# Four attention blocks on eight cores: a new order of the jobs, and another rule for placing unused TensorE products

## What was changed

The functions that issue instructions are not touched: `plan()` alone changes. The table of durations and the offsets in `AHEAD` are other numbers, the list scheduler becomes a function `schedule()` of its own, and the unused products are no longer counted while jobs are picked but afterwards, in `keep_warm()`. A few dependencies of the model change as well, such as `("begun", before)`, which lets a job follow the first stage of another.

```diff
 SLACK = 0.13
-MODE_SWITCH = 0.1
+MODE_SWITCH = 0.095
-FILLER = 0.11
-FILLED_SHARE = 0.85
-FILLED_FROM = 0.4
-ACTIVE = 0.7
-PADDED = 0.6
-STRETCH = 3.4
-FILLED_IF_IDLE = 0.15
-TABLE_STAY = 1.537736602613047e+18
+TABLE_STAY = 5000.0
+AFTER = {"PE": 0.203, "ACT": 0.15, "DVE": 0.135, "POOL": 0.06, "SP": 0.07}
+SELF_WAIT = {"ACT": 0.13, "DVE": 0.115, "POOL": 0.05}
+FILLER = 0.107
+WINDOW = 3.42
+DENSITY = 0.46
+ALL_FILLED_UNTIL = 7.0
 def array_share(job):
-    return 0.25 if job[0] in ("sel", "nm") else 1.0
+    return {"sel": 0.25, "nm": 0.25, "turn": 0.45, "out": 0.45, "pt": 0.45, "col": 0.2, "ctxT": 0.4, "own": 0.45, "wqT": 0.45,
+            "vc": 0.7}.get(job[0], 0.25 if job[0] == "PV" and job[2] == "B" else 0.96)
 AHEAD = {
-    ("PV", 1, 0, 0): -7, ("PV", 1, 0, 1): -554, ("PV", 1, 1, None): -648, ("PV", 2, 0, None): -105,
...
+    ("PV", 0, 0, None): 0.5, ("PV", 0, 1, None): 7.5, ("PV", 1, 0, 1): -3424.5, ("PV", 1, 1, None): -10200.8,
...
     def act(n, count=1, columns=0):
-        return ("ACT", count * (0.14 + 0.095 * columns + n / 1215))
+        return ("ACT", count * (0.062 + 0.095 * columns + n / 1200))
     def dve(n, count=1):
-        return ("DVE", count * (0.1 + n / 960))
+        return ("DVE", count * (0.073 + n / 960))
...
-            add(("turn", 11, t), "R", [mm(P, 0.55), act(P)], outs[SELF])
+            add(("turn", 11, t), "R", [("PE", 0.18), act(P)], outs[SELF])
...
-                gap = start - (clock[e] if early else max(clock[e], free[unit]))
-                if gap > (FILLED_FROM if sum(r[1] for r in recent) > ACTIVE * STRETCH else FILLED_IF_IDLE):
-                    n = int(gap / FILLER / 2 + 0.5) if start < COLD_UNTIL else int(max(1.0, FILLED_SHARE * (gap - 0.1) / FILLER))
-                    fillers[j] = n, PAIRED[0] if early else unit
-                    recent.append((start, n * FILLER))
-                elif start - clock[e] > FILLED_IF_IDLE and free[unit] >= there \
-                        and sum(r[1] for r in recent) < ACTIVE * STRETCH:
-                    fillers[j] = int(max(1.0, PADDED * (start - clock[e]) / FILLER)), unit
-                    recent.append((start, fillers[j][0] * FILLER))
+def keep_warm(jobs, order, banks, starts):
...
+    def area(a, b):
+        total = sum(share * max(0.0, min(b, s + c) - max(a, s)) for s, c, share in spans)
+        return total + sum(n * FILLER * max(0.0, min(b, z) - max(a, s)) / (z - s) for s, z, _, _, _, n in gaps if n)
+    for gap in gaps:
+        if gap[1] < ALL_FILLED_UNTIL:
+            gap[5] = gap[2]
+    at = BEGIN["PE"] + WINDOW
+    while at < clock:
+        while area(at - WINDOW, at) < DENSITY * WINDOW:
+            options = [g for g in gaps if g[5] < g[2] and at - WINDOW < g[0] and g[0] < at]
+            if not options:
+                break
+            max(options, key=lambda g: (g[2] - g[5], g[0]))[5] += 1
+        at += 0.2
+    return {job: (n, unit) for _, _, _, job, unit, n in gaps if n}
```

More of the change, by code:

```diff
@@ L202 @@
[L202 to L206, removed]
@@ L212 @@
[L212 to L216, removed]
@@ new lines @@
+    ("Sd", "m", 1): 477.25, ("acc", 0, 0, None): -959.25, ("acc", 0, 1, None): -45, ("acc", 1, 0, 0): -605.5,
+    ("acc", 1, 0, 1): 303.5, ("acc", 1, 1, None): -274.25, ("acc", 2, 0, None): -765.25, ("att", 0): 22.5,
+    ("att", 1): 597, ("att", 2): -48, ("att", 3): -108, ("bias", "b2", 0): 413.5, ("bias", "b2", 2): -236,
[3 rows of a table added]
+    ("bias", "m", 1): 143.5, ("col",): 670.25, ("colx",): -193.5, ("ctxT",): -140.5, ("ffn", 0, 0): -303.5,
+    ("ffn", 0, 1): 188.5, ("ffn", 0, 2): -119.75, ("ffn", 0, 3): -15, ("ffn", 1, 0): 8.5, ("ffn", 1, 1): -207.75,
@@ new lines @@
+    ("ffn", 1, 2): -2516.5, ("ffn", 1, 3): -12, ("gate", 0): -35.75, ("gate", 1): -450.75, ("gate", 2): 62.75,
+    ("gate", 3): 3.5, ("h1", 1): 182.25, ("h2", 0): -102, ("h2", 1): 55.75, ("hat", 0, 0): 167.25, ("hat", 0, 2): -65,
+    ("hat", 0, 3): -15, ("hat", 1, 0): -4, ("hat", 1, 1): 5799.25, ("hat", 1, 2): 141.75, ("hat", 1, 3): -3789.75,
+    ("hat", 10, 0): 444.25, ("hat", 10, 1): -69, ("hat", 2, 0): -16, ("hat", 2, 1): -198.25, ("hat", 2, 2): -16.25,
+    ("hat", 3, 0): -433, ("hat", 3, 1): 24.5, ("hat", 3, 2): -3095.25, ("hat", 3, 3): 88.75, ("hat", 4, 0): 18.25,
@@ new lines @@
+    ("hat", 4, 1): -2459.5, ("hat", 4, 2): 137, ("hat", 4, 3): 112.75, ("hat", 5, 1): -91.25, ("hat", 5, 2): -52,
+    ("hat", 5, 3): 47.25, ("hat", 6, 0): 1458.25, ("hat", 6, 1): -226.25, ("hat", 7, 0): -26.25, ("hat", 8, 0): 0.5,
+    ("hat", 8, 1): 26.5, ("hat", 9, 0): 153, ("hid", 0): -2245.25, ("hid", 2): 92.25, ("hid", 3): -572.75,
[3 rows of a table added]
+    ("lin", 2): 55.75, ("load", "bc0"): 370.75, ("load", "ctx"): -863.5, ("load", "mask"): -57,
+    ("load", "rows"): -0.5, ("load", "w0"): 216, ("load", "x0"): 13.75, ("load", "x1"): -0.25, ("mask",): 278.5,
@@ new lines @@
+    ("mid", "k", 0, 0): 2.25, ("mid", "k", 0, 1): -513, ("mid", "k", 1, 0): -3, ("mid", "kc", 0): 30.25,
+    ("mid", "kc", 1): 16.5, ("mid", "q", 0, 0): 3.25, ("mid", "q", 0, 1): 6.5, ("mid", "q", 1, 0): -58,
+    ("mid", "q", 2, 0): 31, ("mid", "q", 2, 1): -1.25, ("mom", 0, 0): 3050.5, ("mom", 0, 1): 631.75,
+    ("mom", 0, 2): 48, ("mom", 0, 3): 19.75, ("mom", 1, 0): 531.5, ("mom", 1, 1): 1.5, ("mom", 1, 2): 118.25,
+    ("mom", 1, 3): -340, ("mom", 10, 0): -516.5, ("mom", 10, 1): -353, ("mom", 2, 1): 34.25, ("mom", 2, 2): 7,
@@ new lines @@
+    ("mom", 2, 3): 42, ("mom", 3, 0): -1.25, ("mom", 3, 1): -398, ("mom", 3, 2): -116, ("mom", 3, 3): 7.5,
+    ("mom", 4, 1): 15.25, ("mom", 4, 2): -208.5, ("mom", 5, 0): 531.75, ("mom", 5, 3): 17, ("mom", 6, 1): 10.75,
+    ("mom", 7, 0): -1.25, ("mom", 7, 1): -29, ("mom", 8, 0): -515.5, ("mom", 8, 1): 71.5, ("mom", 9, 0): 125.5,
+    ("mom", 9, 1): 0.25, ("nm", 0, 0, None): 6.75, ("nm", 0, 1, None): -8, ("nm", 1, 0, 0): -6,
+    ("nm", 1, 0, 1): 1072.75, ("nm", 1, 1, None): -2.75, ("nm", 2, 0, None): -2094.25, ("nm", 2, 1, None): -76.5,
@@ new lines @@
+    ("nma", 10): -39, ("nma", 11): 17.25, ("nma", 8): 15.75, ("nma", 9): -502.75, ("ones", "k", 0, 1): -138,
+    ("ones", "kc", 1): 60.75, ("out", 0, 0, None): 706.75, ("out", 0, 1, None): -15, ("out", 1, 0, 0): 1030.5,
+    ("out", 1, 0, 1): 220.25, ("out", 1, 1, None): -1268.25, ("out", 2, 0, None): -9.25, ("out", 2, 1, None): 61.75,
[4 rows of a table added]
+    ("qzero", 1): 99, ("qzero", 3): 17.75, ("qzero", 4): 242, ("rstd", 0, 0): 3.75, ("rstd", 0, 1): 36,
+    ("rstd", 0, 2): -5.5, ("rstd", 0, 3): -60.25, ("rstd", 1, 0): 588.5, ("rstd", 1, 2): 48, ("rstd", 1, 3): 596,
@@ new lines @@
+    ("rstd", 10, 0): 326.5, ("rstd", 10, 1): 719.75, ("rstd", 2, 0): -25.75, ("rstd", 2, 1): 1.5,
+    ("rstd", 2, 2): -156.5, ("rstd", 2, 3): 43.25, ("rstd", 3, 0): -434, ("rstd", 3, 1): 216.25,
+    ("rstd", 3, 2): 642.5, ("rstd", 3, 3): -463, ("rstd", 4, 0): -104.25, ("rstd", 4, 1): 319.5,
+    ("rstd", 4, 2): 221.75, ("rstd", 5, 0): -334.5, ("rstd", 5, 1): 15.75, ("rstd", 5, 2): 186.25,
+    ("rstd", 5, 3): 112.5, ("rstd", 6, 0): -303.5, ("rstd", 6, 1): 27, ("rstd", 7, 0): 14.5, ("rstd", 7, 1): 773.25,
@@ new lines @@
+    ("rstd", 8, 0): 10.75, ("rstd", 8, 1): 36.5, ("rstd", 9, 0): -3, ("rstd", 9, 1): -10, ("scale", 12): -662.25,
+    ("scale", 13): -664.25, ("scale", 14): -716.75, ("scale", 15): -64.75, ("scl", 1, 0): -25.25, ("scl", 1, 2): -2.5,
+    ("scl", 1, 3): -94.75, ("scl", 10, 0): -4, ("scl", 10, 1): -22.5, ("scl", 6, 0): 621.5, ("scl", 6, 1): 6.75,
+    ("scl", 7, 0): -228.25, ("scl", 7, 1): 142.75, ("scl", 8, 0): -9.75, ("scl", 8, 1): -0.5, ("scl", 9, 0): 28.75,
+    ("sel", "k", 0, 0): 507.25, ("sel", "k", 1, 0): -3211.25, ("sel", "k", 1, 1): -0.75, ("sel", "kc", 0, 0): 7519,
@@ new lines @@
+    ("sel", "kc", 0, 2): -10696.8, ("sel", "kc", 0, 3): -1496.75, ("sel", "q", 0, 0): 23.75,
+    ("sel", "q", 1, 0): -281.5, ("sel", "q", 2, 1): -5, ("sels",): -6.25, ("split",): -3.25,
+    ("stk", "k", 0, 1): 652.75, ("stk", "kc", 1): -281, ("stk", "q", 0, 1): -78.75, ("stk", "q", 1, 1): -11,
+    ("stk", "q", 2, 0): 40.75, ("store", 0): 22.25, ("store", 1): -4.5, ("turn", 0, 0): 6.5, ("turn", 0, 1): 1020.5,
+    ("turn", 0, 2): 216.5, ("turn", 0, 3): 28, ("turn", 10, 0): 610.75, ("turn", 10, 1): 512, ("turn", 11, 0): -14.25,
@@ new lines @@
+    ("turn", 11, 1): 22.5, ("turn", 11, 3): -16.75, ("turn", 2, 0): 274.75, ("turn", 2, 1): -754.75,
+    ("turn", 2, 3): 358.5, ("turn", 3, 0): -603.5, ("turn", 3, 1): -13.75, ("turn", 3, 3): 9.5,
+    ("turn", 4, 0): 246.25, ("turn", 4, 1): -116.75, ("turn", 4, 2): 75.75, ("turn", 4, 3): 1.5,
+    ("turn", 5, 0): -83.75, ("turn", 5, 1): 55.25, ("turn", 5, 3): -61.5, ("turn", 7, 0): 1.5, ("turn", 7, 2): -119,
+    ("turn", 7, 3): 7.25, ("turn", 8, 0): 23.5, ("turn", 8, 1): -1419.5, ("turn", 9, 0): 26.75, ("v", 0, 0): 4136.75,
[4 rows of a table added]
@@ L255, in mm, with then @@
     def mm(n, count=1, fp32=True):
-        return ("PE", count * (0.005 + n / (592 if fp32 else 2390)))
```

(181 more changed lines are left out.)

52 lines of the change are left out of this document (11 added, 41 removed), and 22 rows, old and new, of the table AHEAD.

## What the kernel has to compute

```python
def block0(x, ctx):                       # 16 heads of 8, causal, keys of x and of ctx together
    q, k, v = heads(ln(x) @ w_qkv + b_qkv)
    kc, vc = heads(ctx @ w_ckv + b_ckv)
    p = softmax(where(mask, q @ cat(k, kc).T * scale, -inf))
    x = x + p @ cat(v, vc)
    return x + gelu(ln(ln(x)) @ w1 + b1) @ w2 + b2
def block1(x, ctx):                       # 16 heads of 8
    x = x + attention(ln(x), ln(x)) @ Wo1 + bo1
    x = x + attention(ln(x), ctx) @ Wo2 + bo2
    lin, g = split(ln(x) @ Wff1 + bff1)
    return x + (lin * g * sigmoid(1.702 * g)) @ Wff2 + bff2
def block2(x, ctx):                       # one head
    x = ln(ln(attention(x, x) + x) + x)
    x = ln(ln(attention(x, ctx) + x) + x)
    return ln(gelu(gelu(x @ f0 + b0) @ f1 + b1) + x)
def block3(x, ctx):                       # one head
    return x + softmax(x @ Wq @ (ctx @ Wk).T * d ** -0.5) @ (ctx @ Wv)
```

## Baseline

| | us |
|---|---|
| time, median of 3 runs (268.7 to 269.5) | 268.98 |
| profiled execution, span of the slowest core (core 4) | 267.9 |
| spans of the 8 cores | 265.2 to 267.9 |
| TensorE matmul busy | 255.6 |
| VectorE busy | 186.7 |
| ScalarE busy | 162.7 |
| GpSimd busy | 64.6 |

### Profiler output for the unedited kernel

The page is one execution under the profiler, slowest core; times in us unless marked ns, Lnnn a source line. Parts: engine busy times, 40 slices in busy tenths (PEclk is TensorE's granted clock), DMA queues, the critical chain, the costliest instruction groups (busy, mean ns, idle before and its releaser), DMA issues.

```text
span 267.9 us, 6981 instructions; the slowest of 8 cores (265.2 to 267.9 us)
## 1 busy us (share of the span) xinstructions
PE 255.6 (95%) x2423; PEld 161.4 (60%) x2423; DVE 186.7 (70%) x523; ACT 162.7 (61%) x297; POOL 64.6 (24%) x182
## 2 busy tenths in 40 slices
PE   6999999999999999999899999999999999999986
PEld 4666576665566655666545454555455578867763
DVE  6587888899963589488579988836666455547651
ACT  3645565556578833666976777777767755441342
POOL 3185342111221104041033122102413311014220
PEclk9979999999999995799999999999999999999999
DMA  5693160000000220000400000400000000000000
GB/s 132 160 269 108 58 184 1 2 2 2 1 2 2 38 35 0 2 1 1 119 4 0 2 0 2 117 6 2 0 4 2 0 2 0 2 1 4 0 0 20
DMA packets 9895, 8.64 MB, mean 32 GB/s; under 512 B 2189, under 2 KB 9479, under 8 KB 9735
## 3 DMA queue, kind: packets, MB, share of 16 engines
q1 hardware_dynamic: 9239, 7.66, 11.3%
q10 hardware_dynamic: 624, 0.54, 0.7%
HBM read 6.26 MB, written 1.94 MB: 31 GB/s over the span
## 4 chain that ended last, share of the span: by engine, by line
PE 87%; DVE 5%; issue 2%; ACT 2%; DMA 1%; POOL 1%; ACTq 0%; DVEq 0%; POOLq 0%
PE psum L1027 13%; PE psum L997 12%; PE psum L960 7%; PE psum L1127 7%; PE psum L924 6%; PE psum L1048 4%; PE psum L1023 3%; PE psum L952 3%; PE psum L1065 3%; PE psum L1167 3%; PE psum L976 3%; PE psum L876 3%; PE psum L956 2%; PE psum L891 2%; DVE mx L1527 2%
## 5 line engine op out<-in xcount | busy, mean ns | idle before, releaser
L1527 DVE TENSOR_REDUCE mx<-psum 128x2 f32<-128x308 f32 (+5 forms) x176 | 95.1, 583 | 21.1 <-PE psum L952 7.5
L1361 ACT ACTIVATE E<-psum 128x1024 f32<-128x1024 f32 (+1 forms) x72 | 70.3, 977 | 33.9 <-PE psum L997 24.8
L1127 PE MATMUL psum<-identb 128*128 128x256 bf16 x206 | 36.5, 297 | 4.2 <-POOL nhalf L1858 2.0
L997 PE MATMUL psum<-q_stack,k_stack 100*128 100x256 bf16 (+1 forms) x224 | 35.9, 271 | 0.0
L1027 PE MATMUL psum<-E,v_self 128*9 128x256 f32 (+1 forms) x448 | 33.5, 366 | 0.0
L960 PE MATMUL psum<-k_stack,q_stack 100*128 100x512 bf16 (+3 forms) x96 | 29.4, 331 | 0.6 <-DVE tm L1687 0.4
L1127 PEld LDWEIGHTS psum<-identb 128*128 128x128 bf16 x206 | 21.4, 107 | 11.7 <-DVE mx L1527 3.5
L1814 POOL TENSOR_TENSOR rs<-mv,nhalf 128x1 f32<-128x1 f32 x34 | 18.8, 556 | 39.0 <-DVE mv L1487 38.7
L1832 POOL TENSOR_SCALAR nm<-mx 128x8 bf16<-128x8 f32 x28 | 6.8, 242 | 87.4 <-DVE mx L1527 63.9
L997 PEld LDWEIGHTS psum<-q_stack,k_stack 100*128 100x128 bf16 x224 | 21.0, 100 | 6.9 <-issue 2.3
L1349 ACT COPY q_stack<-psum 4x512 bf16<-4x512 bf16 x28 | 15.9, 569 | 6.3 <-PE psum L976 6.1
(11 more groups left out here) (218 smaller groups left out, 446.3 us busy)
## 6 DMA issues: line engine op xcount, KB each, us to landing
wset<-in_weights SPq DMA_DIRECT2D x1, 1664.0 KB, 15.6
q_stack<-q_scratch SPq DMA_DIRECT2D x6, 192.0 KB, 3.5
bc<-in_bc SPq DMA_DIRECT2D x1, 960.0 KB, 9.6
wset<-in_weights SPq DMA_DIRECT2D x1, 832.0 KB, 7.0
q_scratch<-parts SPq DMA_DIRECT2D x3, 192.0 KB, 2.4
q_scratch<-parts SPq DMA_DIRECT2D x3, 128.0 KB, 2.3
k_stack<-k_scratch SPq DMA_DIRECT2D x2, 192.0 KB, 3.6
x<-in_x SPq DMA_DIRECT2D x2, 128.0 KB, 3.7
```

Source lines behind the costliest of these rows:

```text
L997: mm = pe.matmul(ps[:, j * HT:j * HT + HT - q0], k, q, start=True, stop=not masked)
L1127: pe.matmul(ps, identb[:, :], identb[:, :].unsqueeze(1).to_broadcast([P, 2, P]), start=True, stop=True)
L1361: r = act.activation(e[:, :, 0:m], ps.rearrange("p (j t) -> p j t", j=4)[:, :, 0:m], ACT.Exp)
L1527: dve.tensor_reduce(o, src, AX.X, ALU.max).then_inc(frees(job), 1)
```

## Forecast, written ahead of the run

The prediction took TensorE to set the end, busy 255.6 of 267.9 us. From 268.98 us it took 3 us for the order and 1.5 us for the placement: about 264.5 us, range 259.5 to 271.0.

## On the chip

New time over old: 1.0222, so slower.

The kernel takes 275.62 us (median, 275.41 to 275.95) where the kernel before took 269.5 us beside it. The ratio is 1.0222, with a 95% interval of 1.0182 to 1.0262: slower, and outside the range that was given.

What follows compares the result with a forecast made beforehand.

Steps and rivals of the forecast that it cites:

- TensorE sets the end, and the clock reaches it: Whole kernel: TensorE, busy 255.6 of 267.9 us, sets the end, and its lowered clock delays that end.
- The 6.7 us that full speed was said to be worth: TensorE's two slow-clock stretches, 13 to 20 and 95 to 113 us: full speed there would be worth 6.7 us.
- The new order gains 3 us: All jobs moved by new ranks: the order takes 3 us, some 6%, of about 49 us without kernel work.
- the 49 us in which TensorE did no work of the kernel: TensorE's span: 36.5 us of 206 unused products plus 12.3 us not busy, about 49 us.
- The new placement gains 1.5 us: Unused products given out after the order is fixed: gains 1.5 us, under a quarter of the 6.7 us.
- The strongest way to the other side: Thinner filling or clustered small products cost another slow stretch, 5 us, giving 271 us; chance of slower 0.24.

## Looking back

### Why the prediction missed

**The main cause.** The time was lost to TensorE's clock. The slowest core ran for some 50 us at half speed, where it was 14 us before. In the kernel before, cores whose clock held (0.997 or 0.998) ended at 262.1 to 262.8 us; in the changed kernel no core of five executions was granted more than 0.946, and they ended at 267.5 to 274.2 us. With the products on 32 rows spread over all 128, which held the clock through the middle, the changed kernel took 266.18 us instead of 275.62 us.

As a split of the loss: against the new order with the clock held from end to end (the old rule, products on 128 rows, 264.45 us) the changed kernel pays 11.2 us; the old order pays 3.3 us against its own (266.06 us). That is 7.8 us lost, less the 1.6 us that the order gains there. The three differences make up the 6.2 us between the two kernels by construction, so they divide the loss and do not test it. It takes both halves of the change: the new rule on the old order cost 0.5 us (269.90 us), the old rule on the new order brought the time back to 270.14 us.

**TensorE sets the end, and the clock reaches it: right.** The unused products shrank by 18.8 us of busy time and the kernel became slower. In the one profiled execution a core with 17 us less at half speed ended 5.5 us earlier. The 6.7 us that full speed was said to be worth were somewhat large: in the kernel before, cores at full clock ended 5.1 to 5.8 us before the slowest core of its profiled execution (267.9 us).

**The new order gains 3 us: mis-sized.** With the clock held, on 128 rows, it gained 1.6 us; on 32 rows, between cores of equal clock (0.987), 0.2 us. The estimate was 6% of the 49 us in which TensorE did no work of the kernel; 3% at the most came.

**The new placement gains 1.5 us: this step failed.** It cost 5.5 us on the new order. It was taken that a rule which counts how much of the array is in use puts the unused products where the clock needs them, as far as there are pauses. What was left out is which pauses the rule counts. In `keep_warm()` a pause begins only when the next job's PSUM bank is free. Between 95 and 108 us the plan of the new order holds 2.4 us of pauses (2.2 us in the run), each one of over 0.1 us a wait for a bank, and the rule finds no room. Even with every pause that it counts filled only three products stood between 90 and 130 us, and the time was 274.15 us; the old rule, which has a branch for waits on a bank, placed 20 there on the same plan, and the time was 270.14 us. On the old order the new rule placed 16 between 100 and 120 us and cost 0.5 us. That these 20 products alone bring the time back was not tried. What thinner filling does give was no term of the sum: with the products on 128 rows three of the four cores of the changed kernel that were granted 0.997 ended at 260.6 to 260.8 us, and with the old rule the first of eight at 262.2 us.

**The strongest way to the other side: right in kind, too small.** Thinner filling and small products that cluster were to cost one more slow stretch, 5 us, and 271 us in all. There were three slow stretches on the slowest core for two before, and the middle one grew from 10 us to 27 us; the time came to 275.62 us. It was given 0.24, although the trace before had a sign of what it hangs on: its longer slow stretch held many products on 32 rows (24 of the 168 in the 10 us from 101 us on), and the change moves those too.

What made the new order so sensitive was then shown directly: with the same products on 128 rows instead of 32 the changed kernel took 266.18 us, 9.4 us less, and the clock stayed full from 108 to 136 us. The values in these products changed with it, which no run separates from the rows. What of the order's many moves did it, the operand products standing elsewhere or the pauses around them, was not taken apart.

### What to carry to other kernels

Where TensorE is the bottleneck, an order is timed by two things, its waits and the clock that it leaves; a plan with fixed durations sees only the first, and here less than 2 us of waits saved went with some 8 us of clock lost. Unused products that look like waste can be what holds the clock: before thinning them out, read the granted clock by stretches, on all cores, and check which pauses the rule counts, those in which a job waits for its PSUM bank as well. Products on a part of the array, many together and next to a pause, are where to look first.

### What was not expected of the hardware

Here products on 32 of 128 rows kept the clock up less than products on all rows: with the same number, columns and order the stretch from 108 to 136 us went from a granted clock of 0.51 to 1.00. The Trainium skill, "TensorE: Matmul & The Clock Gate", Part 1, tells of a monitor that releases the throttle by how busy the array is; here TensorE was busy 95% of that stretch by the profile and stayed at half speed for 27 us, so the busy share of a profile doesn't foretell the clock.

How long the clock stays low differs from core to core. In one execution of the changed kernel it stayed low in the middle for 10.2 us on core 2 and 13.7 us on cores 3 and 6 (in two pieces, with full speed between), and for 27.3 us on cores 4, 5 and 7.
